# The first twelve copies of the second layer's stacked keys, issued at units 37 to 39 in place of 15 to 17

## The diff under test

NS is 44. `FIRST_STACK` is the unit behind whose load the first four of the copies 0 to 11 are issued; four more follow each of the next two loads. Copies 12 to 23 stay behind loads 40, 41 and 42.

```diff
-        FIRST_STACK, SECOND_STACK, STACKS = 15, NS - 4, 4
+        FIRST_STACK, SECOND_STACK, STACKS = NS - 7, NS - 4, 4
```

## The computation

```python
x = x + L0_xattn(layernorm(x), ctx, w_q, w_k, w_v, w_o)          # 16 heads of 32, no bias
x = x + L0_ffn(layernorm(x), gate_w, balance_bias, w1, w2)       # 8 experts of 1024, all computed, top 2 weighted
x = x + L1_xattn(layernorm(x), ctx, ctx, Wq, bq, Wk, bk, Wv, bv, Wo, bo)
x = x + L1_ffn(layernorm(x), Wg, ln_scale, ln_bias, W1, b1, W2, b2)   # 8 experts of 128, top 1
# layernorm: eps 1e-5; all weights, x and ctx are float32
```

## The kernel as it stood

| what | value |
| --- | --- |
| time, median of 3 runs | 285.33 us (274.07 to 288.3) |
| profiled execution, its own time | 276.48 us |
| span of the slowest core in it | 274.7 us (cores 268.1 to 274.7) |
| busy: PE, DVE, ACT, POOL | 85%, 77%, 70%, 27% of the span |
| DMA | 53.48 MB, mean 195 GB/s |
| chain that ended last | PE 52%, DVE 28%, ACT 8%, issue 5%, DMA 4% |
| a stage load of 1 MB, issue to landing | median 8.4 us |
| a copy Kst<-KT of 90.2 KB, issue to landing | median 7.5 us |

### Profiler output for the unedited kernel

One profiled execution on the slowest core, in us unless ns is written; L12 is line 12 of the kernel. 1 busy time (PEld: TensorE's weight loads), 2 busy tenths in 40 slices (PEclk: granted clock), 3 DMA queues, 4 the chain that ended last, 5 costly groups with the idle time before them and its releaser, 6 DMA issues.

```text
span 274.7 us, 7064 instructions; the slowest of 8 cores (268.1 to 274.7 us)
## 1 busy us (share of the span) xinstructions
PE 233.7 (85%) x2936; PEld 176.1 (64%) x2936; DVE 212.3 (77%) x383; ACT 192.2 (70%) x388; POOL 75.5 (27%) x92
## 2 busy tenths in 40 slices
PE   6677999868859888898887799999989798788894
PEld 1345645547646555898787779789936486563482
DVE  2559586787784988979999978995979799965631
ACT  2547667989994764798878967973984689872330
POOL 1020074079999300000000000000039999100000
PEclk9799999996895999799999889999999979999999
DMA  6995579965554897997999999899898000000001
GB/s 129 246 358 180 135 230 219 260 217 148 131 140 132 274 307 156 279 328 243 313 320 305 328 340 340 267 339 309 250 289 223 11 0 2 4 0 2 0 2 30
DMA packets 10214, 53.48 MB, mean 195 GB/s; under 512 B 1649, under 2 KB 1777, under 8 KB 4678
## 3 DMA queue, kind: packets, MB, share of 16 engines
q1 hardware_dynamic: 10182, 53.03, 64.4%
HBM read 48.39 MB, written 0.20 MB: 177 GB/s over the span
## 4 chain that ended last, share of the span: by engine, by line
PE 52%; DVE 28%; ACT 8%; issue 5%; DMA 4%; SPq 1%; POOL 1%; POOLq 0%; ACTq 0%
PE psum L538 42%; DVE shared L1143 7%; DVE W L1143 6%; PE psum L660 4%; DMA shared<-in_ctx 4%; DVE negmax L1220 4%; ACT shared L988 2%; ACT shared L978 2%; DVE KT L1143 2%; ACT W L918 2%; DVE tok L1177 1%; PE psum L648 1%; PE psum L672 1%; PE psum L636 1%; DVE bst L1167 1%
## 5 line engine op out<-in xcount | busy, mean ns | idle before, releaser
L918 ACT ACTIVATE W<-stage 128x512 f16<-128x512 f32 x120 | 66.9, 622 | 10.8 <-DMA stage<-in_wk 5.9
L1143 DVE SCALAR_TENSOR_TENSOR W<-stage,W 128x512 f16<-128x512 f32 x100 | 65.5, 719 | 8.1 <-ACT W L918 7.7
L486 POOL TENSOR_TENSOR W<-stage,W 128x512 f16<-128x512 f32 x36 | 43.4, 1213 | 17.8 <-DVE W L1154 15.5
L507 POOL TENSOR_TENSOR rstd<-ve,mhalf 100x1 f32<-100x1 f32 x4 | 2.2, 555 | 146.1 <-DVE ve L1175 127.8
L538 PE MATMUL psum<-ctxH,W 128*128 128x361 f16 x192 | 34.7, 338 | 4.1 <-DVE ctxH L1383 3.7
L660 PE MATMUL psum<-small,shared 100*128 100x100 f32 x192 | 27.0, 284 | 12.8 <-DVE shared L1143 11.3
L538 PE MATMUL psum<-xT,W 128*128 128x100 f16 x720 | 35.4, 208 | 1.9 <-issue 1.0
L538 PEld LDWEIGHTS psum<-xT,W 128*128 128x128 f16 x720 | 34.0, 98 | 2.9 <-issue 2.4
L660 PEld LDWEIGHTS psum<-small,shared 100*128 100x128 f32 x192 | 21.5, 158 | 20.8 <-issue 18.1
L538 PE MATMUL psum<-W,ctxH 128*128 128x512 f16 x144 | 32.9, 379 | 0.0
L1220 DVE TENSOR_REDUCE negmax<-psum 100x1 f32<-100x722 f32 x32 | 28.8, 903 | 5.2 <-PE psum L648 5.1
(11 more groups left out here) (137 smaller groups left out, 320.5 us busy)
## 6 DMA issues: line engine op xcount, KB each, us to landing
stage<-in_w SPq DMA_DIRECT2D x36, 1024.0 KB, 8.4
Kst<-KT SPq DMA_DIRECT2D x48, 90.2 KB, 7.5
stage<-in_wq SPq DMA_DIRECT2D x2, 1024.0 KB, 10.2
stage<-in_wv SPq DMA_DIRECT2D x2, 1024.0 KB, 11.4
stage<-in_wo SPq DMA_DIRECT2D x2, 1024.0 KB, 11.9
shared<-in_ctx SPq DMA_DIRECT2D x4, 361.0 KB, 7.2
stage<-in_wk SPq DMA_DIRECT2D x4, 256.0 KB, 6.7
stage<-in_wk SPq DMA_DIRECT2D x1, 1024.0 KB, 15.1
```

What stands on the lines that cost most here:

```text
L486: nc.gpsimd.tensor_tensor(out[:, 1, :], src, out[:, 0, :], ALU.subtract).then_inc(lo_pool, 1)
L918: nc.scalar.activation(out[:, 0, :], src, copy, scale=W_SCALE)\
L1143: return v.scalar_tensor_tensor(out, src, scale, high, ALU.mult, ALU.subtract)
```

## Expected

VectorE's splits, then TensorE bound units 15 to 17; full DMA engines delay late loads. At most 1 us gain and 0 to 3.3 us overrun gave net about +2 us, 285.33 to 287 us; range 275 to 291.5 us.

## On the chip

The edit cost 1.8% of the run time.

| what | before | after |
| --- | --- | --- |
| time, median | 279.97 us (274.07 to 288.3, 4 runs) | 279.44 us (278.92 to 284.99, 4 runs) |
| ratio after / before | | 1.018, 95% interval 1.0142 to 1.0218 |
| profiled execution, its own time | 276.48 us | 279.27 us |
| span of the slowest core in it | 274.7 us | 277.5 us |

Both medians are over executions of which some had one die at a lower clock, so the ratio, which leaves those out, is the comparison: the change costs 1.8%, about 5 us. The spans in the table differ by only 2.8 us, as the slowest core before was late already at the last SiLU (191.02 us, against 186.38 us on the slowest core after); the median of the eight spans went from 271.3 to 275.6 us.

A forecast was written before the change was run, and what follows sets the result against it.

The forecast's parts named there:

- No gain at units 15 to 17 beyond 1 us: Units 15 to 17: loads 16 to 18 land sooner, but splits follow VectorE's order, so at most 1 us is gained.
- The cost per copy, given as two rates: Late DMA stretch: twelve copies, 1.08 MB, take 3.5 us at 309 GB/s or 8.3 us at 131 GB/s.
- The slack of the late loads, 2.9 us for unit 39 and 5 us for unit 40: Loads 39 and 40, landing in the median 8.4 us, would be in about 2.9 and 5 us before ScalarE wants them.
- The overrun, between nothing and 3.3 us, which became about +2 us: Late loads behind eight or twelve copies overrun their slack by 0 to 3.3 us, on the chain; net about +2 us.
- the copies themselves were in before the first scores: Second layer's score matmuls start at 213 us; the moved copies should be in by then.
- The other side, fewer issue gaps of TensorE between 111 and 160 us: Early copies stretch loads and TensorE's issue gaps there; if late slack holds, the kernel ends 3 us earlier, at 282 us.

## Afterwards

### Why the forecast had the place and the direction right and the size too small

The main cause: twelve copies of 90.2 KB, issued among the last loads, hold the DMA engines ahead of loads 38 to 40. ScalarE on the slowest core then waits 1.51, 4.00 and 2.32 us for units 38, 39 and 40, one behind the other, and the way from the last SiLU to the second layer's first row maximum grows from 23.4 to 29.0 us in the median core. With the copies left out the kernel took 273.66 us, a ratio of 0.9998 to the kernel before; with them issued at both the old place and the new, 278.93 us, a ratio of 1.0168, next to 1.018 for the change. Cut to 2 KB each at the same places they cost nothing (1.002), so it is their transfer that costs.

The forecast was about +2 us; the ratio says about 5. Its range, 275 to 291.5 us, came mostly from the spread of the runs before and is so wide that the time falling into it tests little of the account.

Point by point:

- *No gain at units 15 to 17 beyond 1 us.* Borne out, and even that was not seen: leaving the copies out of both places gives 0.9998 (0.9954 to 1.0042). The chain there, before the change, runs through VectorE and TensorE, and no load that it waited for stood behind those copies.
- *The cost per copy, given as two rates.* The forecast left 3.5 to 8.3 us open for twelve copies. The traces of the two slowest cores give an estimate of the rate. From 115 to 175 us before, loads alone moved 18.61 MB with the 16 DMA engines 94.1% busy: 0.941 x 60 = 56.5 us, 3.03 us for a MB. From 175 to 215 us the queue's rows (packets, MB, share of 16 engines) are, before and after:

```profile
q1 hardware_dynamic: 1887, 10.58, 86.4%
```

```profile
q1 hardware_dynamic: 2235, 10.13, 101.5%
```

  Twelve copies are 1.11 MB. Before, 0.864 x 40 = 34.6 us less 9.47 MB x 3.03 leaves 5.9 us for twelve; after, 40.6 us less 7.91 x 3.03 leaves 16.6 us for 24, so 8.3 us for twelve. These are estimates, since packets of loads and copies overlap and the loads are taken to move as fast in both windows. They say 130 to 190 GB/s for the copies against 330 for the loads. So the rate of the loads was too high a bound, and the window in which the copies were probably alone (131 GB/s) is one end of what was found. For load 39, with eight copies ahead of it, the forecast allowed 2.3 to 5.5 us and the median landing grew by 6.7 us (7.7 to 14.4); for load 40, with twelve, it allowed 3.5 to 8.3 us and the landing grew by 6.9 us (10.0 to 16.9). That load 39 loses more than its eight copies take by these rates is not explained by a run here.
- *The slack of the late loads, 2.9 us for unit 39 and 5 us for unit 40.* About right for the core that it was read on, the slowest (3.5 and 4.8 us by the landings in its trace), and too large for half of the others. On that core and three more ScalarE had itself waited 3.70 us for TensorE before the last SiLU, and unit 39 had landed 3.5 to 4.2 us ahead of its split; on the other four it had waited 0.8 to 1.5 us, and unit 39 had 0.6 us or less. In the median core unit 39 had 2.1 us and unit 40 3.2 us. With four of the twelve copies moved, 2 to 2.8 us of transfer by the rates above, the time did not change by what can be measured (ratio 0.9979, 0.994 to 1.0018), but ScalarE waited up to 1.2 us for a load.
- *The overrun, between nothing and 3.3 us, which became about +2 us.* This term was mis-sized; it measured about 5.6 us. How +2 comes out of it the forecast does not say: the middle is 1.7, and 3.3 less the 1 us of gain is 2.3. To take the larger of the two overruns was right: units 39 and 40 are split one behind the other, and what the wait for 39 has delayed already, the late unit 40 does not delay again. Counted from the last SiLU, and against the time at which it was split before, unit 39 landed 5.3 us late in the median core and unit 40 5.8 us, and the way to the first row maximum grew by 5.6 us: 4.4 us up to the sum into x, behind units 38 and 39, and 1.2 us more up to the next norm's copy, behind unit 40. What was wrong is the size of both, from a landing that grew by more than was reckoned for unit 39 and from the slack of one core for both.
- *TensorE's idle time behind the last SiLU, which the forecast did not have.* Between the last SiLU and the sum into x, TensorE was idle without a wait that the profile shows ("issue") for 0.4 us in the median core before and 2.0 us after. With the copies left out it was 0.6 us, with the copies cut to 2 KB 0.2 us, with the copies at both places 2.5 us: it goes with what the copies move, as the waits for the loads do. On two of the eight cores after, the sum into x waited for TensorE last and not for a split. How a transfer comes to hold TensorE up no run here shows.
- *What was left aside and did not matter.* ScalarE waited 3.30 us for unit 41 on the slowest core, but the step that holds its split, from the norm's copy to the first row maximum, stayed at 9.2 us in the median: TensorE's chain there is longer than the wait. And the copies themselves were in before the first scores: those wait for VectorE's Qst, not for Kst.
- *The other side, fewer issue gaps of TensorE between 111 and 160 us.* The way from the gate to the last SiLU went from 79.8 to 79.3 us in the median, a tenth of what the change cost later. TensorE's "issue" idle time in it fell from 6.6 to 5.4 us in the mean of the cores, but the cores differ by far more than that, 4.0 to 8.8 us before, so a gain is not shown.

That a load waits for what was issued ahead of it on its queue is told by the traces: load 40, issued behind twelve whole copies, landed after 16.9 us in the median core, and behind twelve copies of 2 KB after 8.8 us. The Trainium skill, "DMA: Bandwidth & Descriptors", section "Queues, rings and completion order", states that each DMA engine takes the descriptors of a queue's ring in order; these traces agree.

The copies' low rate stands in the rows above. The Trainium skill, "SBUF — State Buffer", section "Door 1: The DMA port swizzle", states that a DMA's bandwidth depends on how many of 16 ports its partitions reach, and by its table a block of 32 partitions, as each copy has, reaches 8. The estimated rate, about half that of the loads over 128 partitions, would fit; no run here changed the number of partitions, so that this is the reason is not shown.

### What to carry to other kernels

A transfer moved to where the DMA engines are full costs its own transfer time at its own rate, and for the small copies inside SBUF here that rate was about half that of the large loads: read it from a window in which such copies run nearly alone. Then hold it against the slack of each load that will stand behind it, on every core and not only on the slowest: here the slowest core had 3.5 us for unit 39 and four others 0.6 us or less. For loads that are consumed one behind the other, take the largest overrun, not the sum. Four copies cost nothing that could be measured in time and twelve cost 1.8%, so the loss did not grow in step with the copies.

### What the runs showed of the hardware beyond that

TensorE's clock fell on the slowest core after a wait. It had stood idle for 2.53 us, waiting for the normed rows that came behind unit 40, when the second layer's queries began at 208.12 us; its timeline after, then the granted clock (the figure ahead of the DMA share) of the stretch after and of the same work before:

```profile
208.74 0.70 PE L538 MATMUL psum<-xT,W 128*128 128x100 f16 x12
...
209.33 1.20 PE L538 MATMUL psum<-xT,W 128*128 128x100 f16 x12
```

```profile
209.00:212.00 3.00, 3.00 (x38) 2.71 (x36) 1.98 (x4) 1.33 (x3) 0.61 (x1) 0.55 0.94 257
```

```profile
206.00:209.00 3.00, 3.00 (x56) 2.65 (x57) 3.00 (x4) 1.27 (x4) 2.92 (x3) 1.00 1.10 230
```

A granted clock of 0.55 is mostly the lower level, 1.2 GHz, and the same twelve matmuls took 1.20 in place of 0.70 us. On that core the step from the norm's copy to the first row maximum took 10.8 us, against 9.2 us in the median; the other cores show a full clock there. The run with the copies at both places shows the same on one core, again its slowest: TensorE idle for 2.02 us, a granted clock of 0.58 in the query matmuls, and 10.8 us for the step. So a wait of 2.0 to 2.5 us that goes back to a late load was followed on these two cores by 1.6 us more, at the lower clock. After the change the first of them had a span of 277.5 us and the next core one of 276.3 us, so the clock set up to 1.2 us of that execution's time. Why it fell on that one core and not on the others no run here shows.
